# Last attention group reordered, and routing weights carried in the rows, in a gated cross-attention and mixture-of-experts block

## The chip, the cores and the metric

The kernel runs on one core of a Trainium2 chip. The metric is the device time of one execution in microseconds (us). TensorE is called PE, VectorE DVE, ScalarE ACT, GpSimd POOL and SyncE SP. A matrix product has its weights loaded first (PEld) and then streams (PE). PE, DVE, ACT, POOL and SP each run their own instruction list in order; semaphores connect them.

## The reference, cut to what matters

```python
# x: (32, 64, 128)   ctx: (32, 64, 128)   16 heads of 64   8 experts of 512   top 2
x = x + tanh(g_xattn) * attention(ctx, layernorm(x))   # softmax over ctx and x tokens, padding masked
xn = layernorm(x)                                      # 2048 tokens of 128
p = softmax(xn @ gate_w.T);  p2, idx = top_k(p, 2);  p2 = p2 / sum(p2)
out = 0
for k in range(2):
    eid, ew = idx[:, k], p2[:, k]
    pos = running count of earlier tokens with the same expert in choice k
    valid = pos < 320                                  # the capacity
    disp[eid, pos] += xn where valid                   # (8, 320, 128)
    y = (silu(disp @ wi_gate.T) * (disp @ wi_up.T)) @ wo.T    # per expert
    out += ew * y[eid, pos] where valid
x = x + tanh(g_ffn) * out
```

## The kernel before, in words

**Attention.** The 32 batches go in 8 groups of 4. A group has 8 slots, one for each of its 8 units (a half of the heads of one batch). In the slot of unit u, PE makes the scores of u (`scores`), turns the probabilities of unit u-1 (`transpose_probs`) and multiplies unit u-2 with its tokens (`mix`, bank `pxb`). DVE takes the row maximum of the next unit's scores (`row_max`), ACT takes the exponentials (`softmax`), POOL divides (`normalise`). Full fp32 accuracy comes from splitting numbers in two parts: ACT writes the rounded part (`probs_round`, `px_round`, `weights_round`), DVE the rest (`probs_rest`, `px_rest`, `weights_rest`), and a product is three matmuls (`product`, L837). The output projection of group g-1 is spread over the slots of group g in pieces of heads (`out_heads`, three matmuls a head; `HEADS_OF_SLOT_LAST` for the last group).

**Routing of a finished group.** `copy_y`, `transpose_y`, `residual` (DVE), `token_rstd` (POOL), `token_norm` (DVE), `transpose_xn`, `copy_xnt` (ACT), `route_logits` (PE), `route` (DVE, top two experts), `positions` (PE, six small matmuls that count earlier tokens), `place` (DVE, computes the slot), then `scatter`: POOL sends four sets of 128 rows to the table `x_slots` in HBM by indirect DMA. All intermediate products of this chain use one PSUM bank, `r_bank` ("rb"). In the last group (group 7, where `more` is false) the routing of group 5 runs and that of group 6 begins; the rest of group 6 and all of group 7 follow after the slots. "Last group" below always means group 7; its unit numbers are 56 to 63.

**Weights.** Each of the 8 experts has three matrices that PE turns (`turn_weights`, 4 transposes each), ACT rounds and DVE subtracts: 24 turns t = 0 to 23 in the order `W_TURNS`, in four banks in rotation, all after the last group. They share the engines' lists with what is left of the routing, in an order written out by hand.

**Experts.** SP loads the rows of an expert from `x_slots` (`load_inputs`), PE turns them (`turn`, L1064), and eight units of gate, up and down products follow. `turn_back` and DVE's `copy_rows` (L1401) bring the result to token rows, and POOL sends them by indirect DMA to `y_tokens`, those of the last expert to `y_late` (L614).

**The end.** SP and ACT load both choices of every token (`pick`, L327) and the late rows (`load_late`, L331). ACT scales the second choice, DVE multiplies the first by its weight and adds x (L1440), POOL adds the two for three quarters of the tokens and DVE for one (L648, L1445), DVE adds the late rows times their weight (L1455), and SP stores four quarters (L440). The routing weights are kept on chip in `wts_all` and `wts_late`, which POOL fills in `count_tokens`.

Of the kernel before, what the change touches and what calls it, by code (L numbers as in the profile page):

```python
# [36 lines left out]
ROW = D + 1  # L37
# [10 lines left out]
HEADS_OF_SLOT_LAST = {0: (0, 3), 1: (3, 6), 2: (6, 8), 3: (8, 11), 4: (11, 14), 5: (14, 16)}  # L48
assert ROWS % P == 0 and CAP <= 512 and NG % 2 == 0


def flamingo_block(nc, x, ctx_in, mask, g_xattn, g_ffn, g1, b1, g2, b2, Wq, Wkv, Wout,
# [7 lines left out]
    with ExitStack() as ctx:  # L60
# [77 lines left out]
        wts_g = sb("wts_g", [P, TC, TOP_K])  # L138
        wts_all = sb("wts_all", [P, NT, TOP_K])
        wts_late = sb("wts_late", [P, NT, TOP_K])  # L140
        wt_late = sb("wt_late", [P, NT])
        row_i = sb("row_i", [P, 2, SC], U32)

# [89 lines left out]
        gap_done, ratio_done, wts_done = sem("gap_done"), sem("ratio_done"), sem("wts_done")  # L233
        onehot_done, pos_done, counts_step = sem("onehot_done"), sem("pos_done"), sem("counts_step")
        slot_done = sem("slot_done")
        x1_stored, in_x1, wts_kept = [sem("x1_stored0"), sem("x1_stored1")], sem("in_x1"), sem("wts_kept")
# [11 lines left out]
        late_empty, late_sent, late_kept = sem("late_empty"), sem("late_sent"), sem("late_kept")  # L248
        late_in = [sem(f"late_in{r}") for r in range(4)]
        late_weighed = sem("late_weighed")  # L250
        first_part_done, second_part_done = sem("first_part_done"), sem("second_part_done")
        both_done, last_both_done = sem("both_done"), sem("last_both_done")
        final_done, stored = sem("final_done"), sem("stored")
# [29 lines left out]
        W_BANK = (sc_bank[0], q_bank[0], sc_bank[1], q_bank[1])  # L283
# [20 lines left out]
        def turned_into(part, p, j):  # L304

            return xe_t[:, p, part, 0:512] if j == 0 else xe_t[:, p, part, 512:ROWS]

# [22 lines left out]
        def load_late(eng, r):  # L330
            eng.dma_start(pairs(late[:, 4 * r:4 * r + 4]), pairs_of_rows(y_late[r * 512:(r + 1) * 512, :])  # L331
                          ).then_inc(late_in[r], 16)

        @block.sync
        def _(sp):
# [26 lines left out]
            for n in range(2, 5):  # L362
# [4 lines left out]
                if n == 2:  # L367
                    sp.wait_ge(empty_ready, 2)
# [69 lines left out]
            for r in range(4):  # L438
                sp.wait_ge(final_done, 4 * r + 4)
                sp.dma_start(pairs_of_rows(out_flat[r * 512:(r + 1) * 512, :]), pairs(part[:, 4 * r:4 * r + 4])  # L440
                             ).then_inc(stored, 16)
# [4 lines left out]
        def _(pool):  # L446
# [8 lines left out]
            for s in (wts_kept, late_kept, counts_step, y_copied):  # L455
                pool.sem_inc(s, 1)
# [26 lines left out]
            pool.memset(empty[:, D:ROW], EMPTY).then_inc(empty_ready, 1)  # L483
# [67 lines left out]
            def count_tokens(n):  # L551
                pool.wait_ge(pos_done, n + 1)
                for c in range(TC):
# [3 lines left out]
                pool.wait_ge(wts_done, n + 1)  # L557
                apart(pool)
                pool.tensor_tensor(wts_late[:, bass.ds(n * TC, TC), :], wts_g[:],
                                   onehot[:, :, E - 1].rearrange("p (c k) -> p c k", k=TOP_K), ALU.mult  # L560
                                   ).then_inc(late_kept, 1)
                pool.tensor_copy(wts_all[:, bass.ds(n * TC, TC), :], wts_g[:]).then_inc(wts_kept, 1)
# [12 lines left out]
            def group(g, h, p, y, tail, ln, more):  # L575
                for i in range(HALVES):
# [67 lines left out]
            for r in range(3):  # L644
                quarter = slice(4 * r, 4 * r + 4)
                pool.wait_ge(first_part_done, 4 * r + 4)
                pool.wait_ge(second_part_done, 4 * r + 4)
                pool.tensor_tensor(part[:, quarter], part[:, quarter], y_pick[:, 1, quarter], ALU.add  # L648
                                   ).then_inc(both_done, 1)
# [832 lines left out]
```

## Time and profile before

| | |
|---|---|
| Median of 3 runs | 418.23 us (417.2 to 418.42) |
| The profiled execution's own time | 417.49 us |
| Its span in the trace | 415.7 us |
| PE busy | 377.0 us, 91% of the span |
| DVE busy | 304.6 us, 73% |
| ACT busy | 296.2 us, 71% |
| POOL busy | 204.2 us, 49% |

The 1.79 us between the span and the profiled execution's own time lie around the traced instructions. Times in the trace are counted from the start of the span. The last group's slots begin at 236.0 us, its last unit's second product ends at 272 us, the first expert starts at 300.1 us, PE finishes at 396.3 us, and the last store lands at the end of the span.

### The profile page before, as it was taken

The page shows a single profiled execution, that of the slowest core. Times are in us where ns is not written, and L with a number is a line of the kernel's source. Part 1 is how long each engine was busy: PE and PEld are TensorE (multiplying, and loading weights), DVE is VectorE, ACT ScalarE, POOL GpSimd, SP SyncE. Part 2 cuts the span into 40 slices and gives each one's busy share as a digit, 9 for nine tenths or more (in the row PEclk, how much of TensorE's full clock was granted, in tenths as well). Part 3 has the DMA queues.
Part 4 walks back from the last instruction along what each step waited for, and adds up shares of the span by engine and source line. Part 5 has one row for each costly group of instructions (what it writes and reads, how often), then busy time and mean ns, then how long its engine had stood idle before and what let it go on. Part 6 is the DMA issues. An engine that isn't in the chain of part 4 may idle for free.

```text
span 415.7 us, 8891 instructions
## 1 busy us (share of the span) xinstructions
PE 377.0 (91%) x2830; PEld 346.3 (83%) x2830; DVE 304.6 (73%) x827; ACT 296.2 (71%) x962; POOL 204.2 (49%) x267
## 2 busy tenths in 40 slices
PE   7989899999999999999999999887799999999900
PEld 7977789899899889889889878676699998999900
DVE  2537667778878878888876776868777776777757
ACT  3669888888888888888888867646666666666540
POOL 5435525445674674764772653635103443455471
PEclk9999999999999999999999999996999999999975
DMA  6369000021143142130030030054501111220076
GB/s 188 104 130 154 27 0 2 25 73 45 39 122 96 45 134 75 44 107 13 13 102 14 16 114 2 14 156 149 179 0 48 51 55 51 60 64 27 20 228 203
DMA packets 38581, 31.06 MB, mean 75 GB/s; under 512 B 2952, under 2 KB 34961, under 8 KB 38544
## 3 DMA queue, kind: packets, MB, share of 16 engines
q1 hardware_dynamic: 34304, 24.82, 22.3%
q0 software_dynamic: 2304, 4.20, 3.1%
q10 hardware_dynamic: 1936, 1.58, 1.2%
q8 instruction: 19, 0.31, 0.3%
q14 instruction: 18, 0.15, 0.1%
HBM read 18.51 MB, written 12.62 MB: 75 GB/s over the span
## 4 chain that ended last, share of the span: by engine, by line
PE 72%; DVE 10%; POOL 5%; issue 5%; DMA 4%; ACT 3%; POOLq 0%; DVEq 0%; ACTq 0%; SPq 0%
PE q L837 14%; PE pxb L837 12%; PE sc L928 12%; PE yb L837 11%; PE tr L937 6%; PE sc L837 6%; DMA xe<-x_slots 2%; POOL probs L534 2%; DVE px L1182 2%; DVE part L1440 2%; PE sc L924 2%; PE q L880 1%; DMA y_pick<-y_tokens 1%; PE tr L1064 1%; PE rb L851 1%
## 5 line engine op out<-in xcount | busy, mean ns | idle before, releaser
L706 ACT ACTIVATE probs<-sc,neg_max 128x128 f32<-128x128 f32 x256 | 90.6, 366 | 33.6 <-DVE neg_max L1226 32.0
L534 POOL TENSOR_TENSOR probs<-probs,rsums 128x512 f32<-128x512 f32 x64 | 66.7, 1043 | 50.6 <-DVE rsums L1231 50.5
L618 POOL DMA_INDIRECT y_tokens<-ye,row_i x35 | 37.1, 1060 | 64.0 <-DMA y_tokens<-ye,row_i 23.4
L928 PE MATMUL sc<-XT,q 128*128 128x128 f32 x512 | 67.6, 275 | 0.0
L928 PEld LDWEIGHTS sc<-XT,q 128*128 128x128 f32 x512 | 62.7, 193 | 0.1
L837 PE MATMUL pxb<-probs_t,X 128*128 128x512 f32 x192 | 60.3, 422 | 2.0 <-DVE px L1182 1.9
L1226 DVE TENSOR_REDUCE neg_max<-sc 128x4 f32<-128x512 f32 x64 | 44.2, 691 | 21.8 <-PE sc L928 16.6
L837 PE MATMUL q<-lat_t,A 128*128 128x256 f32 x360 | 57.0, 295 | 1.1 <-DVE lat_t L1182 0.9
L837 PE MATMUL yb<-px,Bw 128*128 128x256 f32 x384 | 56.8, 286 | 0.7 <-ACT yt L723 0.5
L1182 DVE TENSOR_TENSOR probs_t<-tr,probs_t 128x512 fp32r<-128x512 f32 x64 | 43.9, 686 | 12.9 <-ACT probs_t L714 11.7
L706 ACT ACTIVATION_READ_ACCUMULATOR probs<-sc,neg_max 128x1 f32 x256 | 52.1, 204 | 0.0
L802 ACT ACTIVATE silu<-sc 128x320 f32<-128x320 f32 x64 | 28.0, 438 | 33.5 <-PE q L837 33.4
L837 PEld LDWEIGHTS yb<-px,Bw 128*128 128x128 f32 x384 | 50.0, 191 | 1.1 <-issue 0.7
L837 PEld LDWEIGHTS q<-lat_t,A 128*128 128x128 f32 x360 | 46.5, 190 | 1.5 <-DVE lat_t L1182 1.2
L1407 DVE TENSOR_TENSOR hid_full<-silu,q 128x320 f32<-128x320 f32 x64 | 31.2, 487 | 22.3 <-ACT silu L802 22.2
L1182 DVE TENSOR_TENSOR px<-pxb,px 128x512 fp32r<-128x512 f32 x64 | 43.6, 681 | 1.9 <-ACT px L719 1.9
L719 ACT CAST px<-pxb 128x512 fp32r<-128x512 f32 x64 | 38.5, 602 | 5.6 <-PE pxb L837 3.2
L937 PE MATMUL tr<-ident,probs 128*128 128x128 f32 x256 | 39.3, 276 | 3.5 <-POOL probs L534 3.2
L837 PE MATMUL sc<-xe_t,ewt 128*128 128x320 f32 x192 | 41.0, 322 | 0.5 <-DVE xe_t L1182 0.3
L837 PE MATMUL q<-xe_t,ewt 128*128 128x320 f32 x192 | 38.5, 309 | 0.0
L714 ACT CAST probs_t<-tr 128x512 fp32r<-128x512 f32 x64 | 37.9, 593 | 0.7 <-PE tr L937 0.5
L571 POOL DMA_INDIRECT x_slots<-xn,slot x32 | 32.5, 1014 | 11.5 <-issue 7.9
(191 smaller groups left out, 724.9 us busy)
## 6 DMA issues: line engine op xcount, KB each, us to landing
x_slots<-empty SPq DMA_DIRECT2D x1, 2580.0 KB, 16.9
xe<-x_slots SPq DMA_DIRECT2D x8, 322.5 KB, 3.6
y_tokens<-empty SPq DMA_DIRECT2D x2, 1024.0 KB, 6.5
ew_early<-in_L_ffn_wi_gate_dram SPq DMA_DIRECT2D x5, 256.0 KB, 2.9
ew_early<-in_L_ffn_wi_up_dram SPq DMA_DIRECT2D x5, 256.0 KB, 3.3
ew_early<-in_L_ffn_wo_dram SPq DMA_DIRECT2D x5, 256.0 KB, 4.1
tok<-in_ctx_dram SPq DMA_DIRECT2D x8, 128.0 KB
tok<-in_x_dram SPq DMA_DIRECT2D x8, 128.0 KB
```

What stands on the lines that cost most here:

```text
L534: pool.tensor_tensor(probs[:, i % 2], probs[:, i % 2], rsums[:, i % 2].unsqueeze(2).broadcast_to((P, PAIRS, P)), ALU.mult).then_inc(norm_d ...
L571: pool.indirect_dma_start(x_slots, bass.IndirectOffsetOnAxis(slot[:, p, i:i + 1], 0), xn[:, p, c], None, bounds_check=SLOTS - 1, oob_is_er ...
L618: pool.indirect_dma_start(y_tokens, bass.IndirectOffsetOnAxis(row_i[:, p, c:c + 1], 0), ye[:, p, c], None, bounds_check=TOP_K * N - 1, oob ...
L706: act.activation(probs[:, r, j], sc_bank[r][:, j * P:(j + 1) * P], ACT.Exp, bias=neg_max[:, r, j:j + 1], accum_out=sums[:, r, j:j + 1]).th ...
L714: act.copy(probs_t[:, i % 2, 0], tr_bank[:]).then_inc(tr_hi, 1)
L719: act.copy(flat(px[:, p, 0, b, 8 * hf:8 * hf + 8]), px_bank[:]).then_inc(px_hi, 1)
L837: mm = pe.matmul(o, w(a), v(b), start=start and t == 0, stop=stop and t == 2, **kw)
L928: mm = pe.matmul(s[:, j], flat(q[:, p, b, h:h + 2]), XT[:, p, b], start=False, stop=j == PAIRS - 1, skip_group_check=True)
L937: mm = pe.transpose(tr_bank[:, j * P:(j + 1) * P], probs[:, i % 2, j], ident[:])
L1182: dve.tensor_tensor(out_lo, full, hi.bitcast(F32), ALU.subtract).then_inc(done, 1)
L1226: dve.tensor_reduce(neg_max[:, i % 2], sc_bank[i % 2][:].rearrange("p (j k) -> p j k", j=PAIRS), AX_X, ALU.max, negate=True).then_inc(max_ ...
L1407: dve.tensor_tensor(hid_full[:, u % 4], silu[:, u % 2], q_bank[u % 2][:, 0:CAP], ALU.mult).then_inc(hid_done, 1)
```

## The change: what it does

1. **Routing of group 6 ahead, in its own bank.** In the last group the 16 heads of group 6's output projection stand in slots 0, 1, 3 and 4 (3, 5, 4 and 4 heads) where they stood in slots 0 to 5 (3, 3, 2, 3, 3, 2). `copy_y` of group 6 moves from slot 5 to 4, `transpose_y` and `residual` from slot 6 to 5, `token_norm` from 7 to 6, and `transpose_xn`, `copy_xnt` and `route` into slot 7 or right behind it. The chain of group 6 uses bank q1 (`chain_bank`), so `transpose_y` waits no more for `place` of group 5.
2. **Positions of group 5 behind the mix.** They stand at the end of slot 4 where they stood in slot 5 between scores and heads; `place` of group 5 moves from slot 5 to 4.
3. **The last mix has its own bank** (sc0), so it does not wait for `px_rest` of the mix before it.
4. **Four weight turns moved.** Turns 0 and 1 go into slots 2 and 6 of the last group (PE, ACT and DVE). The last two (22 and 23) get banks of their own, `pxb` and `yb`; their rounding and their rest stand behind those of the first expert's rows, and the first `down` waits for them.
5. **Routing weights travel with the rows.** A row of `x_slots` has 131 numbers where it had 129: the two weights (times tanh of the gate) are written into `xn` by `place` and scattered with it. For each expert DVE takes them out of the loaded rows (two copies of 64x5) and `copy_rows` multiplies by them where it copied. `wts_all`, `wts_late`, POOL's two instructions for them in each group, and their semaphores go.
6. **The end in whole quarters.** DVE makes eight additions of 128x512 (first choice plus x, plus second choice) and three for the late rows; POOL makes one, for quarter 2, which ACT stores. ACT's 16 scalings, DVE's 32 instructions of 128x128 and POOL's three additions go.

The core of the diff:

```diff
-ROW = D + 1
+ROW = D + 1 + TOP_K
-HEADS_OF_SLOT_LAST = {0: (0, 3), 1: (3, 6), 2: (6, 8), 3: (8, 11), 4: (11, 14), 5: (14, 16)}
+HEADS_OF_SLOT_LAST = {0: (0, 3), 1: (3, 8), 3: (8, 12), 4: (12, 16)}
+        W_SLOTS = (2, 6)
+        W_PARKED = 2
+        LAST_MIX_BANK = sc_bank[0]
+        def mix_bank(v):
+            return LAST_MIX_BANK if isinstance(v, int) and v == LAST - 1 else px_bank
+        def chain_bank(n):
+            return q_bank[1] if isinstance(n, int) and n == NG - 2 else r_bank
...
 # PE, in group()
+                    if not more and i == 5:
+                        pe.wait_ge(q_copied, NG * 8)
+                        transpose_y(g - 1)
+                    if not more and i in W_SLOTS:
+                        turn_weights(W_SLOTS.index(i))
+                    if not more and i == 7:
+                        out_heads(g, p, 0, HEADS // 4)
...
-                    if tail and i == 5:
+                    if tail and more and i == 5:
                         positions(g - 2)
...
-                    if not more and i == 6:
-                        pe.wait_ge(slot_done, g - 1)
-                        transpose_y(g - 1)
+                    if not more and i == 4:
+                        positions(g - 2)
                     if not more and i == 7:
-                        out_heads(g, p, 0, HEADS // 4)
+                        transpose_xn(g - 1, 1 - p)
...
 # PE, before the first expert
             turn(0, 0, 0, 1)
             turn(0, 0, 1, 1)
+            pe.wait_ge(w_lo, 3 * E - W_PARKED - 3)
             for _ in range(10):
-                pe.transpose(px_bank[:, 0:P], ident[:], ident[:])
+                pe.transpose(q_bank[1][:, 0:P], ident[:], ident[:])
...
 # POOL, in group()
-                    if tail and i == 6:
-                        scatter(g - 2, p, 0)
                     if not more and i == 6:
                         token_rstd(g - 1)
                         number_tokens(g - 1, 1 - p)
+                    if tail and i == 6:
+                        scatter(g - 2, p, 0)
...
 # DVE, in group()
+                    if not more and i == 5:
+                        residual(g - 1, 1 - p, NG // 2 - 1)
                     if not more and i == 6:
-                        residual(g - 1, 1 - p, NG // 2 - 1)
+                        token_norm(g - 1, 1 - p)
+                    if not more and i in W_SLOTS:
+                        weights_rest(W_SLOTS.index(i))
                     if not more and i == 7:
-                        token_norm(g - 1, 1 - p)
+                        route(g - 1)
...
-                    if tail and i == 5:
+                    if tail and i == (5 if more else 4):
                         place(g - 2, p)
...
 # DVE, place()
-                dve.tensor_scalar(wts_g[:], wts[:], tanhs[:, 1:2], None, ALU.mult).then_inc(wts_done, 1)
+                     dve.tensor_scalar(xn[:, p, :, D + 1:ROW], wts[:], tanhs[:, 1:2], None, ALU.mult))
...
 # DVE, copy_rows() and expert()
-                dve.tensor_copy(dst, r_bank[:, 0:dst.shape[1]]).then_inc(ye_copied, 1)
+                dve.tensor_tensor(ye[:, p, rows], r_bank[:, 0:count * D].rearrange("p (c d) -> p c d", d=D),
+                                  row_w[:, p, rows].unsqueeze(2).broadcast_to((P, count, D)), ALU.mult
+                                  ).then_inc(ye_copied, 1)
...
+                dve.tensor_copy(row_w[0:S, p], xe[0:S, p, :, D + 1])
+                dve.tensor_copy(row_w[S:P, p], xe[S:P, p, :, D + 2])
...
 # the end: DVE, then POOL
+                dve.tensor_tensor(part[:, quarter(r)], y_pick[:, 0, quarter(r)], x1_all[:, quarter(r)], ALU.add
+                                  ).then_inc(first_part_done, 1)
+                dve.wait_ge(picked[1][r], 16)
+                dve.wait_ge(first_part_done, r + 1)
+                dve.tensor_tensor(part[:, quarter(r)], part[:, quarter(r)], y_pick[:, 1, quarter(r)], ALU.add
+                                  ).then_inc(second_part_done, 1)
+            dve.wait_ge(second_part_done, 4)
+            for r in LAST_SUMS:          # (0, 1, 3)
+                dve.wait_ge(late_in[r], 16)
+                dve.tensor_tensor(part[:, quarter(r)], part[:, quarter(r)], late[:, quarter(r)], ALU.add
+                                  ).then_inc(final_done, 1)
+            pool.wait_ge(second_part_done, 3)
+            pool.wait_ge(late_in[2], 16)
+            pool.tensor_tensor(part[:, third], part[:, third], late[:, third], ALU.add).then_inc(third_done, 1)
```

**PE, slots 4 and 5 of the last group.** Names: sc the scores, yb the output projection's bank, tr the turned probabilities, pxb the mix, rb the routing bank. Before:

```order
L837 MATMUL yb<-px,Bw 128x256 x9
L937 MATMUL tr<-ident,probs 128x128 [waits tr_lo,norm_done]
L937 MATMUL tr<-ident,probs 128x128 x3
L837 MATMUL pxb<-probs_t,X 128x512 [waits px_lo,tr_lo]
L837 MATMUL pxb<-probs_t,X 128x512 x2
L924 MATMUL sc<-mask_g,first_row 128x4x64 [waits exp_done]
L928 MATMUL sc<-XT,q 128x128 x4
L990 MATMUL rb<-onehot,before 128x16 [waits counts_step,onehot_done]
```

and now:

```order
L849 MATMUL yb<-px,Bw 128x256 x12
L949 MATMUL tr<-ident,probs 128x128 [waits tr_lo,norm_done]
L949 MATMUL tr<-ident,probs 128x128 x3
L849 MATMUL pxb<-probs_t,X 128x512 [waits px_lo,tr_lo]
L849 MATMUL pxb<-probs_t,X 128x512 x2
L1002 MATMUL rb<-onehot,before 128x16 [waits counts_step,onehot_done]
L1002 MATMUL rb<-onehot,before 128x16
L1003 MATMUL rb<-counts,ones 128x16
L1002 MATMUL rb<-onehot,upto 128x16
```

Slot 4 has one head (three matmuls) more, and the positions, which wait for `onehot_done`, now stand ahead of the next scores.

**POOL, from slot 6 of the last group.** probs is the division of a unit's probabilities, t_var and t_rstd are `token_rstd`, x_slots the scatter. Before:

```order
L534 TENSOR_TENSOR probs<-probs,rsums 128x512 [waits recip_done]
L571 DMA x_slots<-xn,slot 5120x129 [waits slot_done]
L571 DMA x_slots<-xn,slot 5120x129
L541 TENSOR_SCALAR t_var<-t_moments 128x2 [waits t_stats_step]
L543 TENSOR_TENSOR t_rstd<-t_var,minus_half 128x2 [waits t_rstd_step]
L549 COPY xn<-token_f 128x2 [waits xn_free]
```

and now:

```order
L553 TENSOR_TENSOR probs<-probs,rsums 128x512 [waits recip_done,counts_step]
L560 TENSOR_SCALAR t_var<-t_moments 128x2 [waits t_stats_step]
L562 TENSOR_TENSOR t_rstd<-t_var,minus_half 128x2 [waits t_rstd_step]
L568 COPY xn<-token_f 128x2 [waits xn_free]
L584 DMA x_slots<-xn,slot 5120x131 [waits slot_done]
L584 DMA x_slots<-xn,slot 5120x131
```

`token_rstd` of group 6 stands ahead of the scatter of group 5; the division of the last unit stands behind both, as before.

**DVE, the end of the program.** y_pick holds the two choices, x_all the residual, late the late rows. Before:

```order
L1440 SCALAR_TENSOR_TENSOR part<-y_pick,wts_all,x_all 128x128 [waits picked0_3]
L1440 SCALAR_TENSOR_TENSOR part<-y_pick,wts_all,x_all 128x128 x3
L1445 TENSOR_TENSOR part<-part,y_pick 128x512 [waits second_part_done,first_part_done]
L1455 SCALAR_TENSOR_TENSOR part<-late,wt_late,part 128x128 [waits late_in0,both_done,late_weighed]
L1455 SCALAR_TENSOR_TENSOR part<-late,wt_late,part 128x128 x3
L1455 SCALAR_TENSOR_TENSOR part<-late,wt_late,part 128x128 [waits late_in1,both_done]
```

and now:

```order
L1466 TENSOR_TENSOR part<-y_pick,x_all 128x512 [waits picked0_3]
L1470 TENSOR_TENSOR part<-part,y_pick 128x512 [waits first_part_done,picked1_3]
L1475 TENSOR_TENSOR part<-part,late 128x512 [waits late_in0,second_part_done]
L1475 TENSOR_TENSOR part<-part,late 128x512 [waits late_in1]
L1475 TENSOR_TENSOR part<-part,late 128x512 [waits late_in3]
```

Each quarter's four instructions of 128x128 became one of 128x512, DVE no longer waits for POOL's sums, and quarter 2 is POOL's.

## Rows read from the trace of the kernel before

**Rows 1.** The page: busy time, share of the span and instructions of each engine.

```profile
PE 377.0 (91%) x2830; PEld 346.3 (83%) x2830; DVE 304.6 (73%) x827; ACT 296.2 (71%) x962; POOL 204.2 (49%) x267
```

**Rows 2.** Timeline, last group: start us, duration us, engine, line, operation [idle before <-releaser].

```profile
256.72 0.68 DVE L1182 TENSOR_TENSOR px<-pxb,px 128x512 fp32r<-128x512 f32 x1
...
256.84 0.37 ACT L706 ACTIVATE probs<-sc,neg_max 128x128 f32<-128x128 f32 x1 [0.85 <-DVE neg_max L1226]
...
257.54 0.94 PE L837 MATMUL pxb<-probs_t,X 128*128 128x512 f32 x3
...
258.44 1.06 PE L928 MATMUL sc<-XT,q 128*128 128x128 f32 x8
...
259.54 0.69 DVE L1226 TENSOR_REDUCE neg_max<-sc 128x4 f32<-128x512 f32 x1
```

**Rows 3.** Timeline, last group, where instructions are added or moved.

```profile
246.49 0.66 PE L937 MATMUL tr<-ident,probs 128*128 128x128 f32 x4 [0.94 <-POOL probs L534]
...
252.41 1.32 PE L837 MATMUL yb<-px,Bw 128*128 128x256 f32 x9
...
260.74 0.18 DVE L1304 TENSOR_TENSOR placed<-rb,onehot 128x32 f32<-128x32 f32 x1
...
262.15 0.44 PE L967 MATMUL rb<-ident,yt 128*128 128x128 f32 x2 [0.24 <-DVE slot L1315]
```

**Rows 4.** Timeline, from the last mix to the first expert's rows.

```profile
271.24 0.86 PE L837 MATMUL pxb<-probs_t,X 128*128 128x512 f32 x3
...
272.75 0.69 DVE L1182 TENSOR_TENSOR px<-pxb,px 128x512 fp32r<-128x512 f32 x1 [1.43 <-ACT px L719]
...
279.18 0.25 DVE L1252 BATCH_NORM_AGGREGATE t_moments<-t_stats 128x2 f32<-128x6 f32 x2 [0.15 <-DVE t_stats L1248]
...
279.29 0.97 POOL L571 DMA_INDIRECT x_slots<-xn,slot  x1 [0.30 <-issue]
...
280.29 0.25 POOL L541 TENSOR_SCALAR t_var<-t_moments 128x2 f32<-128x2 f32 x1
...
281.38 0.60 DVE L1258 TENSOR_SCALAR xn<-x,t_moments,t_rstd 128x128 f32<-128x128 f32 x2 [0.18 <-POOL t_rstd L543]
...
297.00 0.68 DVE L1182 TENSOR_TENSOR ewt<-q,ewt 128x512 fp32r<-128x512 f32 x1
...
297.95 0.63 PE L1064 MATMUL tr<-ident,xe 128*128 128x128 f32 x4 [1.95 <-DMA xe<-x_slots]
```

**Rows 5.** Windows: stretch, length, busy us (instructions) of PE, PEld, DVE, ACT, POOL, granted clock, DMA share, GB/s.

```profile
283.00:284.00 1.00, 1.00 (x9) 1.00 (x10) 0.44 (x4) 0.37 (x1) 0.95 (x1) 0.88 1.01 360
...
290.00:291.00 1.00, 1.00 (x8) 1.00 (x7) 0.70 (x2) 0.70 (x3) 0.87 (x1) 0.71 0.19 62
...
296.00:297.00 1.00, 0.00 (x0) 0.00 (x0) 1.00 (x3) 0.61 (x2) 0.00 (x0) 1.00 0.90 328
```

**Rows 6.** The tile xe (an expert's rows), all eight loads together.

```profile
DMA to landing us min/median/max: 3.0/3.6/5.2
```

**Rows 7.** Timeline, PE alone, the fifth expert.

```profile
352.04 0.63 PE L1064 MATMUL tr<-ident,xe 128*128 128x128 f32 x4 [0.97 <-DMA xe<-x_slots]
```

**Rows 8.** The tile late (the late rows), all four loads together.

```profile
DMA to landing us min/median/max: 3.5/4.4/5.0
```

**Rows 9.** Timeline, the end of the program.

```profile
399.09 1.14 DVE L1440 SCALAR_TENSOR_TENSOR part<-y_pick,wts_all,x_all 128x128 f32<-128x128 f32 x4 [2.08 <-DMA y_pick<-y_tokens]
...
400.89 7.04 DVE L1440 SCALAR_TENSOR_TENSOR part<-y_pick,wts_all,x_all 128x128 f32<-128x128 f32 x12 [0.66 <-DMA y_pick<-y_tokens]
...
401.85 1.28 POOL L648 TENSOR_TENSOR part<-part,y_pick 128x512 f32<-128x512 f32 x1
...
404.83 0.88 SPq L331 DMA_DIRECT2D late<-y_late  x2
...
407.97 0.69 DVE L1445 TENSOR_TENSOR part<-part,y_pick 128x512 f32<-128x512 f32 x1
408.82 4.29 DVE L1455 SCALAR_TENSOR_TENSOR part<-late,wt_late,part 128x128 f32<-128x128 f32 x16 [0.16 <-issue]
```

More of the change, by code:

```diff
@@ L437, in _ @@
                 load_late(sp, r)
[L438 to L441, printed above, removed]
+            for done, r in enumerate(LAST_SUMS):
+                sp.wait_ge(final_done, done + 1)
+                store(sp, r)
             sp.wait_ge(stored, 64)
@@ L451, in const @@
                 count[0] += 1
[L455 removed]
+            for s in (counts_step, y_copied):
                 pool.sem_inc(s, 1)
@@ L642, in _ @@
             send_piece(E - 1, 1, 1)
[L644 to L649, printed above, removed]
+            third = slice(8, 12)
+            pool.wait_ge(second_part_done, 3)
+            pool.wait_ge(late_in[2], 16)
+            pool.tensor_tensor(part[:, third], part[:, third], late[:, third], ALU.add).then_inc(third_done, 1)
         @block.scalar
@@ L787, in _ @@
             turn_round(0, 0, 1)
+            for t in range(3 * E - W_PARKED, 3 * E):
+                weights_round(t)
             def hid_round(e, u):
@@ L820, in _ @@
             pick(act, 1)
-            act.wait_ge(wts_kept, NG + 1)
-            for r in range(4):
-                act.wait_ge(picked[1][r], 16)
-                for c in range(4 * r, 4 * r + 4):
-                    act.activation(y_pick[:, 1, c], y_pick[:, 1, c], ACT.Copy, scale=wts_all[:, c, 1:2]
-                                   ).then_inc(second_part_done, 1)
             act.wait_ge(late_sent, 16 * SC)
@@ L829, in _ @@
                 load_late(act, r)
+            act.wait_ge(third_done, 1)
+            store(act, 2)
         @block.tensor
@@ L992, in positions, with turn_weights @@
                 mm.then_inc(pos_done, 1)
+            def turn_weights(t):
+                e, j = W_TURNS[t]
+                if bank_used_by(t) is not None:
+                    pe.wait_ge(w_lo, bank_used_by(t) + 1)
+                if j == 0:
+                    pe.wait_ge(in_ew[e], 48)
+                for c in range(FC):
+                    mm = pe.transpose(W_BANK[t][:, c * P:(c + 1) * P], raw_weights(e)[:, j, c], ident[:])
+                mm.then_inc(w_turned, 1)
             def group(g, h, p, y, tail, ln, more):
@@ L1006, in group @@
                         transpose_xn(g - 2, p)
+                    if not more and i == 5:
[3 more added lines that the diff above has]
+                        turn_weights(W_SLOTS.index(i))
+                    if not more and i == 7:
+                        out_heads(g, p, 0, HEADS // 4)
                     if ln and i == 7:
@@ L1392, in _ @@
             turn_rest(0, 0, 1)
+            for t in range(3 * E - W_PARKED, 3 * E):
+                weights_rest(t)
             def hidden_rest(e, u):
```

194 lines of the change are left out of this document (83 added, 111 removed).

## The prediction

> **What bounds the kernel now.** First the page: PE is busy 91% of the span [rows 1], so the three places where PE doesn't set the time are where this change can act. I read the timeline of each.
>
> *The last group.* Two rings turn together there. PE's ring: `px_rest` at 256.72, the next mix at 257.54 (it waits for that rest, one bank), the next scores at 258.44, the row maximum at 259.54 [rows 2]. From 256.72 to 259.54 is 2.82 us, and the next `px_rest` comes 0.61 us behind the maximum (256.11 to 256.72 in the slot before): 3.43 us. The other ring is ACT and DVE: exponentials at 256.84, behind the maximum, and their successors wait for the maximum at 259.54, which ends 260.23: 3.4 us as well. So an insert on PE between the scores and the mix, or on DVE ahead of the maximum, costs time once its slack is gone. ACT's slack is the 0.85 us idle in [rows 2]. PE's: nine matmuls of a projection (1.32 us) stand in slot 4 with the next mix just in time; each further head of three matmuls costs 3 x 1.32 / 9 = 0.44 us.
>
> *From the last mix to the first expert.* One chain: mix of unit 63 at 271.24, its rest at 272.75, the projection, group 7's statistics at 279.18, POOL's `t_var` at 280.29, `token_norm` at 281.38, routing, scatter, the load of the first rows, their transposes at 297.95 behind 1.95 us of idle PE [rows 4]. The 24 weight turns run beside it; their last rest starts at 297.00 and ends 297.68, only 0.27 us ahead of those transposes. Two paths of equal length: shortening the weights alone gives nothing.
>
> *The end.* DVE works from 400.89 to 408.8 and on to 408.82 + 4.29 = 413.11; the span ends 2.6 us later, with the last store [rows 9]. DVE sets this end, not the loads.
>
> **The last group, part by part.** All against the profiled execution's own clock.
>
> Slot 1 has 15 matmuls where it had 9: +0.83 us. In slot 2 the turned probabilities already waited 0.94 us for POOL [rows 3], and turn 0 (0.6 us of PE) takes the place of 6 matmuls of about equal length, so only some 0.2 us of it is left. Slot 3 has 12 for 9: +0.4. Slot 4 has 12 for 9, and the positions ahead of the scores of slot 5, whose first must wait for the onehot of `route`: +0.4 again, of which part is hidden; I carry +1.0 us at the scores of slot 5. `place` takes 260.74 to 262.15, 1.4 us [rows 3]; DVE's idle time in a slot is 1.0 us, so 0.4 of it shows, once, before and after. In slot 6 the transposes of group 6 no longer wait for `place` (that wait ended at 262.15 [rows 3] and pushed the scores of slot 7 by 0.7 us); this gives back 0.6, leaving +0.4 at the scores of unit 63. Turn 1 and its rounding fit (ACT has 0.85 us of idle per slot [rows 2]).
>
> In slot 7 DVE does more than it did: `residual` (1.3 us, now in slot 5) delays the reciprocal of unit 62 by 0.3 us, POOL's `token_rstd` and scatter follow, and the division of unit 63 comes 0.8 us late; then `route` of group 6 holds DVE ahead of the rest of unit 63's probabilities. The last mix, which needs that rest, loses its other wait (its own bank), and one weight turn of 0.4 us is before it as it was. I get +0.7 us for it, 271.9 for 271.24 [rows 4], and the same for its rest, the projection and `copy_y`.
>
> Behind it the chain gains something: in the row at 279.18 the statistics are done at 279.43, but POOL is in a scatter of group 6 that starts 279.29 and lasts 0.97 us, so `t_var` starts at 280.29 [rows 4], 0.86 us late. `place` of group 6 now ends before the projection does, its first two scatters are sent 1.5 us ahead of the statistics, and this wait goes: 0.7 - 0.86 = -0.1 us at `t_var`. What is late next is DVE: two weight rests of 0.6 us stand between the statistics and `token_norm`, which then starts at about 0.0 to +0.6 us against 281.38. I take +0.3 us at the first expert's rows. Bounds: every insert hidden and the POOL wait gained, -0.9 us; nothing absorbed (0.83 + 0.44 + 0.44 + 0.6 of a turn), +2.2 us less 0.86, so +1.4 us.
>
> The weights are off this path now: two turns done earlier and two parked, 4 x 0.6 = 2.4 us less ahead of the first product, so their last rest ends about 295.5 to 296.5. Parked turns cost nothing if ACT and DVE have room behind the first rows: before, DVE is idle 1.6 us there and ACT 1.9 us, and two rests or roundings take 1.2 us. Without that cover: +1.2 us at most.
>
> **The experts.** Two extra copies of 64x5 per expert. Back-to-back instructions of this size in `place` stand about 0.08 us apart, so 0.16 us, inside the 0.35 us for which DVE waits for the next silu: nothing on PE. But they stand ahead of `rows_done`, for which SP waits before it loads the next rows, and a load lands 3.0 to 5.2 us after its issue, 3.6 in the middle [rows 6]. One of the eight held PE: 0.97 us at 352.04 [rows 7]. That one costs 0.16 us more, and rows longer by 2 in 129 (1.6%) add 0.05: +0.2 us. Bounds: 0 and 6 x 0.2 = +1.2 us. `copy_rows` with a factor reads the same PSUM elements in the same pass; the trace has no such instruction, but DVE's other two-input instructions from PSUM are as fast as its copy of their size, so 0, with -0.1 and +0.3 us on the last expert's two pieces as its bounds. POOL's two lost instructions (0.4 us a group) had idle time around them: 0, at best -0.5 us over six groups.
>
> **The end.** The late loads are issued at 404.83 in both kernels (the sending of the last rows and the picks don't change) and land 3.5 to 5.0 us later [rows 8, 9]: 408.3 to about 409.5. Before them DVE needs 8 x 0.65 = 5.2 us from 399.1, which waiting for the picks stretches to about 406; it is free when the late rows land. Then three additions of 0.69 us (the row at 407.97 is one) and one of POOL's, 1.28 us [rows 9]. Can they overlap? Twelve of DVE's instructions took 7.04 us where four took 1.14, so 12 would take 3.4: the other 3.6 us are close to POOL's three additions, 3 x 1.28 = 3.8. In the trace they exclude each other. So from the second landing at 409.3: two more of DVE's and POOL's in series end at 409.3 + 1.4 + 1.3 = 412.0; with full overlap at 410.7. Behind it a store as before, 2.6 us, or four stores close together, which the queues must drain; I take an end of 414.1 for 415.7, -1.6 us. Bounds: -1.1 (series) and -2.3 (overlap, and stores just behind each other).
>
> The Trainium skill, SBUF — State Buffer, "Who interferes with whom", says that VectorE with two SBUF inputs and GpSimd lock one port pair in turn, and that the second one blocks fully. The trace agrees (7.04 us for 12). By that rule alone the end would be the serial bound, 414.6; the sum would then be 0.5 us higher than mine.
>
> **The sum.** +0.3 + 0.2 - 1.6 = -1.1 us: 417.49 - 1.1 = 416.4 us for an execution like the profiled one. That one lies 0.74 us under the median of the runs shown (418.23), so the median should be about 417.1 us, 0.27% less.
>
> **Rivals.**
>
> *The last group's inserts are hidden (faster, 415.9 us).* For it: DVE and ACT idle in every slot, POOL's 0.86 us wait goes, and the slot with a 0.68 us stall loses it. Against it: both rings have no slack on the stretches where the heads and positions stand. It gives -0.9 at the first expert for +0.3: 417.1 - 1.2 = 415.9 us.
>
> *The inserts cost in full and the end is serial (no change, 418.6 us).* For it: 15 matmuls, a `place` and a `route` in slots whose period is already the sum of the ring. +1.4 for +0.3 and -1.2 for -1.6: 417.1 + 1.5 = 418.6 us.
>
> *PE's clock falls before the first expert (slower, 420 us).* Place: the wait for the first rows. The granted clock was down to 0.88 in 283 to 284, behind a stretch of scattered transposes, then at half speed, 1.2 GHz, and back in 290 to 291 (0.71) [rows 5], about 6.8 us in all. It cost nothing, since DVE set the pace. Before the first expert PE is idle for 1.95 us, and the clock stays at 2.4 GHz (1.00 in 296 to 297 [rows 5]). Now PE is done with its turns earlier, so this idle time grows to 2.6 to 3.4 us with little work ahead of it. If the clock falls there and comes back as late as before, 4 to 6.8 us from 300 on run at half speed and lose 2.0 to 3.4 us. It decides as soon as the clock falls in that idle time; in its 1.95 us before, it did not. 417.1 + 2.9 = 420.0 us. Against it: the ten transposes behind the first rows are still there, and two idle microseconds in 278.4 to 280.1 had no effect at once.
>
> The Trainium skill, TensorE: Matmul & The Clock Gate, "Part 4: PE-mode transpose", says that transposes don't count as PE work for the clock as matmuls do. The trace does not agree: from 288 to 290.3 PE did nothing but transposes and the clock rose. By the rule the clock would not have risen before 300, and this rival would have been visible before the change.
>
> *The change doesn't do what it says* can be left out for the order of instructions, which stands in the lists; as to time, it would be that neither the chain nor the end moves: 418.2 us, inside the second rival.
>
> **Chances.** Forecast 0.43 (its own range 416.0 to 418.3); hidden inserts 0.22; full cost 0.17; clock 0.18. A measurement of this kernel tells 0.3% from no change: below 416.98 is faster, above 419.48 slower. Faster: 0.19 of the forecast and 0.21 of the hidden case, 0.40. Slower: 0.14 of the clock, 0.07 of full cost, 0.02 of the forecast, 0.23. The same: 0.37. The range for 8 in 10 is 415.0 to 420.0: below it lie the end with full overlap on top of hidden inserts, above it a clock that comes back late.
>
> **What would show it.** In the changed profile: (1) the last mix of unit 63 at 271.9 (right from 271.3 to 272.6); (2) `t_var` of group 7 directly behind the statistics, without a wait for a scatter; (3) PE's transposes of the first rows between 297.1 and 299.4, still waiting for the load, the last rest ahead of them done before 297; (4) granted clock 1.00 from 296 to 310; (5) the PE idle before an expert's transposes at most 1.3 us, in one or two experts; (6) DVE's last addition or POOL's at 411 to 412.2 less the shift, and the span's end 2.6 us behind it. The forecast is wrong if the first expert starts more than 1.5 us away from 300.1, if the clock row shows 0.5 behind 297, or if the end behind PE's last work is shorter by less than 1 or by more than 2.5 us.

## The result: slower by 0.55%

The changed kernel took 419.83 us (median of 18 executions, 418.12 to 421.91) where the kernel before, on the same chip, took 417.37 us (18 executions, 416.0 to 418.99). The ratio is 1.0055, with a 95% interval of 1.0037 to 1.0072. The forecast was 417.1 us, 0.27% less than the 418.23 us that it started from. The two profiled executions differ by 1.5 us, the medians by 2.5 us: what follows accounts for the 1.5 us, and the clock of the other executions comes at the end.

The profiled execution of the changed kernel took 419.02 us and has a span of 417.2 us, 1.5 us more than before.

```profile
PE 375.2 (90%) x2830; PEld 346.9 (83%) x2830; DVE 301.0 (72%) x820; ACT 290.5 (70%) x946; POOL 198.9 (48%) x250
```

This is the busy line of its page. Against [rows 1] PE has 1.8 us less work, DVE 3.6 us, ACT 5.7 us and POOL 5.3 us, and the program is longer. So the loss is a wait, and the question is where.

### Up to the end: 0.75 us gained

The timeline of the changed kernel, from the last mix to the first expert's rows (start us, duration us, engine, line, operation, idle time before it and its releaser), answers to [rows 4]:

```profile
271.87 0.94 PE L849 MATMUL sc<-probs_t,X 128*128 128x512 f32 x3
...
273.47 0.69 DVE L1201 TENSOR_TENSOR px<-sc,px 128x512 fp32r<-128x512 f32 x1 [1.20 <-ACT px L730]
...
279.63 0.25 DVE L1271 BATCH_NORM_AGGREGATE t_moments<-t_stats 128x2 f32<-128x6 f32 x2 [0.15 <-DVE t_stats L1267]
...
280.08 0.22 POOL L560 TENSOR_SCALAR t_var<-t_moments 128x2 f32<-128x2 f32 x1 [1.36 <-DVE t_moments L1271]
...
281.14 0.60 DVE L1277 TENSOR_SCALAR xn<-x,t_moments,t_rstd 128x128 f32<-128x128 f32 x2
...
297.83 0.63 PE L1082 MATMUL tr<-ident,xe 128*128 128x128 f32 x4 [1.83 <-DMA xe<-x_slots]
```

The last mix starts at 271.87 (271.24 before), and POOL is free when the statistics are done: `t_var` starts 0.20 us behind them, with 1.36 us of idle time before it, where it stood behind a scatter for 0.86 us. The first expert's rows are turned at 297.83, 0.12 us earlier than before.

The clock, by windows (stretch, length, busy us and instructions of PE, PEld, DVE, ACT and POOL, granted clock, DMA share, GB/s), answers to [rows 5]:

```profile
283.00:284.00 1.00, 1.00 (x7) 1.00 (x6) 0.58 (x1) 0.39 (x1) 0.79 (x1) 0.50 0.96 335
290.00:291.00 1.00, 1.00 (x6) 1.00 (x5) 0.84 (x2) 0.58 (x1) 0.69 (x2) 0.50 0.10 31
296.00:297.00 1.00, 0.00 (x1) 0.00 (x0) 0.81 (x2) 0.00 (x0) 0.00 (x0) 1.00 0.70 257
```

It falls to half speed earlier than before and comes back later (0.50 in both of the first two rows, 0.88 and 0.71 before), 10.2 us in all where it was 6.8 us. In this profile it is up in 296 to 297.

Of the experts' loads one still holds PE, for 0.31 us at 351.20, where [rows 7] had 0.97 us. PE's closing instruction starts at 395.04, beside its last three matmuls, whose records end 0.55 us later, and in the kernel before at 395.79: 0.75 us gained, where the forecast had 0.5 us lost. Below, this start is called the end of PE's program.

### The end: 2.3 us more behind PE's last work

The timeline of the last sums and stores, POOL's, DVE's and those of the two queues, answers to [rows 9]:

```profile
404.57 0.88 SPq L344 DMA_DIRECT2D late<-y_late  x2
...
408.19 1.29 DVE L1475 TENSOR_TENSOR part<-part,late 128x512 f32<-128x512 f32 x2 [2.86 <-DMA late<-y_late]
...
408.91 3.05 SPq L350 DMA_DIRECT2D out_dram<-part  x3
...
409.75 1.26 POOL L660 TENSOR_TENSOR part<-part,late 128x512 f32<-128x512 f32 x1 [8.52 <-DMA late<-y_late]
...
410.09 1.47 DVE L1475 TENSOR_TENSOR part<-part,late 128x512 f32<-128x512 f32 x1 [0.61 <-DMA late<-y_late]
...
411.04 0.39 ACTq L350 DMA_DIRECT2D out_dram<-part  x1
```

The last sum ends at 410.09 + 1.47 = 411.56, 1.55 us earlier than the 413.11 of before. But the span ends at 417.2, 5.65 us behind it, where it was 2.6 us. The chain of waits doesn't show why: its last row is the same sum at 410.09. What SP waited for from 400 on says more (engine and line, what for, us in total, times, longest):

```profile
SPq L60 <- PEq L60: 3.0, 1, 3.0
SPq L60 <- DMA out_dram<-part: 2.0, 1, 2.0
```

Line 60 is the program's end, where all engines meet. The store takes 2.0 us to land, as it should. Then SP waits 3.0 us more, and in the kernel before only 0.2 us, with the same name behind the arrow. That name, PE's sequencer, is the releaser that the view inferred, and PE had been done for some 20 us. The engines' own records name another one. POOL closes its program with a flush, an instruction DRAIN, which no busy time counts. Its record starts while POOL's last work still runs, so what is read here is its end. From the records of both kernels (us from the span's start):

```
            POOL's last instruction ends   POOL's flush ends   SP's wait for the stores ends   span ends
before      407.26                         413.24              415.32                          415.67
changed     411.01                         416.99              414.02                          417.21
```

In both kernels the flush ends 5.98 us behind POOL's last instruction. Before, that was 2.1 us ahead of the stores' end and cost nothing. The change gave POOL a sum that starts at 409.75, so now the flush ends 2.97 us behind the stores, and everybody waits for it: in both kernels the semaphore on which SP, ACT, DVE and PE wait at the end is set by POOL, behind its flush (at 417.11, and at 415.56 before, there 0.1 us behind SP).

### The profile page after: what moved, and what is told of

The parts are those of the page before. It is cut to its first block, busy times and chain, and to the rows that moved or that the text cites. A ratio compares the mean times of both kernels' runs of the same rounds, so it can differ in the third digit from the quotient of the medians.

```text
span 417.2 us, 8828 instructions
## 1 busy us (share of the span) xinstructions
PE 375.2 (90%) x2830; PEld 346.9 (83%) x2830; DVE 301.0 (72%) x820; ACT 290.5 (70%) x946; POOL 198.9 (48%) x250
## 4 chain that ended last, share of the span: by engine, by line
PE 71%; DVE 8%; DMA 6%; POOL 5%; issue 4%; ACT 2%; ACTq 1%; SPq 1%; POOLq 0%; DVEq 0%
PE q L849 14%; PE pxb L849 12%; PE yb L849 11%; PE sc L940 11%; PE sc L849 7%; PE tr L949 6%; POOL probs L553 2%; DVE px L1201 2%; DMA xe<-x_slots 2%; PE sc L936 2%; DMA late<-y_late 1%; DMA wkv_sb<-in_L_xattn_Wkv_dram 1%; PE rb L1147 1%; DMA y_late<-ye,row_i 1%; PE tr L1082 1%
## 5 line engine op out<-in xcount | busy, mean ns | idle before, releaser
L849 PE MATMUL pxb<-probs_t,X 128*128 128x512 f32 x189 | 59.4, 422 | 2.7 <-DVE px L1201 2.7
```

The costliest lines, as they stand in the source:

```text
L849: mm = pe.matmul(o, w(a), v(b), start=start and t == 0, stop=stop and t == 2, **kw)
```

## The experiments

Theory 1: POOL's flush of 5.98 us behind its last instruction sets the end. Theory 2: something else at the program's end does, as TensorE's sequencer. Theory 3: the new order of the last group costs the time. Ratios are to the kernel before, in executions on the same chip.

**The third quarter's last sum on DVE.** An edit of the changed kernel at the end alone; ACT still stores that quarter and SP the other three:

```diff
-        LAST_SUMS = (0, 1, 3)
+        LAST_SUMS = (0, 1, 2, 3)
...
-                sp.wait_ge(final_done, done + 1)
-                store(sp, r)
+                if r != 2:
+                    sp.wait_ge(final_done, done + 1)
+                    store(sp, r)
...
-            third = slice(8, 12)
-            pool.wait_ge(second_part_done, 3)
-            pool.wait_ge(late_in[2], 16)
-            pool.tensor_tensor(part[:, third], part[:, third], late[:, third], ALU.add).then_inc(third_done, 1)
...
-            act.wait_ge(third_done, 1)
+            act.wait_ge(final_done, 3)
```

> The changed kernel, but the last sum of the third quarter goes to VectorE as well, so POOL's last instruction is the sending of rows at 400.1. Theory 1 (POOL's flush at the program's end takes 5.98 us behind its last instruction, in both kernels: 407.26 to 413.24 before, 411.01 to 416.99 after): the flush is over near 407 to 408 and the program ends with its last store, about 413.4 on the span, 3.7 us earlier than after; ratio to before 0.996 to 0.998. It also frees VectorE of the lock, so the last sum takes 0.69 us and not 1.47. Theory 2 (TensorE's sequencer is late at the end, as the row of waits says): the 3.0 us stay, the span ends near 416.4, ratio 1.003 to 1.005. Theory 3 (the last group's order costs the time): as theory 2.

Measured: 415.78 us, ratio 0.9963 (0.994 to 0.9986). Of this kernel's trace, DVE's last sums:

```profile
408.07 1.29 DVE L1472 TENSOR_TENSOR part<-part,late 128x512 f32<-128x512 f32 x2 [2.57 <-DMA late<-y_late]
409.56 1.29 DVE L1472 TENSOR_TENSOR part<-part,late 128x512 f32<-128x512 f32 x2 [0.19 <-DMA late<-y_late]
```

and SP's waits:

```profile
SPq L60 <- DMA out_dram<-part: 2.0, 1, 2.0
SPq L60 <- PEq L60: 0.2, 1, 0.2
```

The 3.0 us are 0.2 us again, and the last sum takes 0.68 us (two, overlapping, in 1.29 us), not 1.47 us. The span is 413.6 us, 3.6 us less than the changed kernel's. The flush ends at 407.95 here, 5.3 us ahead of the stores. One sum moved to the other engine turns 0.55% slower into 0.4% faster. Theories 2 and 3 fall: PE's program and the order of the last group are the same in both.

**The same, and one tiny instruction of POOL.**

```diff
+            pool.wait_ge(late_in[2], 16)
+            pool.memset(empty[:, 0:1], 0.0).then_inc(third_done, 1)
```

> As the run with all four sums on VectorE, and POOL sets one column of 128 rows (128x1) when the third quarter's late rows are there (409.7). Theory 1: the 5.98 us follow a small instruction too, the flush ends near 415.8 and the span at 416.0, 2.5 us later than without the tiny instruction; ratio to before 1.002 to 1.004. If the flush grows with the size of what POOL did, or belongs to the lock, the time is that of the run without it, 0.996 to 0.998. Theory 2: no difference between the two runs.

Measured: 418.92 us, ratio 1.0026 (1.0 to 1.0051), 3.1 us more than without it. POOL's timeline, and SP's wait behind it:

```profile
410.53 0.10 POOL L659 MEMSET empty<- 128x1 f32 x1 [8.15 <-DMA late<-y_late]
```

```profile
SPq L60 <- PEq L60: 2.4, 1, 2.4
```

The instruction takes 0.10 us and ends at 410.63, the flush ends at 416.61: 5.98 us again. So the price doesn't depend on the size of what POOL did, nor on a lock between the engines, since DVE's sums take 1.29 us for two here as well.

**The kernel before, and one tiny instruction of POOL.**

```diff
+            pool.wait_ge(final_done, 12)
+            pool.memset(empty[:, 0:1], 0.0).then_inc(both_done, 1)
```

> The kernel before, and POOL sets one column of 128 rows (128x1) once VectorE has done 12 of its 16 last sums (412.1 in the profile before). Theory 1 (POOL's flush takes 5.98 us behind its last instruction): the flush ends near 412.2 + 6.0 = 418.2 and the program 2.6 to 2.8 us later than before: ratio 1.006 to 1.007. Theory 2 (something else of the changed kernel's end): no change, 0.999 to 1.001.

Measured: 420.29 us, ratio 1.0069 (1.0043 to 1.0095), at the upper end of what theory 1 expected. POOL's timeline, and SP's waits behind it:

```profile
411.66 0.10 POOL L651 MEMSET empty<- 128x1 f32 x1 [4.61 <-DVE part L1457]
```

```profile
SPq L60 <- PEq L60: 2.9, 1, 2.9
SPq L60 <- DMA out_dram<-part: 1.8, 1, 1.8
```

A tenth of a microsecond of work, off every path by the views, makes the kernel before 2.5 us longer. This is the loss of the changed kernel put into the kernel before by itself.

**The two halves of the change.** First the new order of the last group alone (parts 1 to 4 of the change), then the weights in the rows and the new end alone (parts 5 and 6, with POOL's sum). Their diffs are the parts of the change as shown.

> The kernel before with the new order of the last group alone; the weights stay out of the rows and the end is the old one. Theory 1: the stages up to TensorE's last matmul give what the two traces show, 0.1 us at the first expert and at most 0.7 us at the last matmul, and the end is VectorE's as before with POOL's flush covered: ratio 0.998 to 1.000. Theory 3 (the inserts cost in full and the weights' part hides it): ratio 1.002 to 1.004.

> The kernel before with the weights in the rows and the new end (with POOL's sum of the third quarter), and the old order of the last group. Theory 1: TensorE's last matmul 0 to 0.7 us later than in the changed kernel, the last store lands near 414, and POOL's flush ends the program 6.0 us behind its sum, near 417.5: ratio 1.005 to 1.008. Theory 2: the 3.0 us come from where TensorE's program ends, which is another place here: 1.000 or 1.006, either way. Theory 3: 0.996 to 0.998.

Measured: the order alone 417.97 us, ratio 0.9993 (0.9963 to 1.0022); weights and end alone 418.66 us, ratio 1.0036 (1.0009 to 1.0062). The loss is in the second half. In its trace POOL's flush ends at 416.15, 5.98 us behind POOL's sum and 3.0 us behind the stores. The interval of 1.0036 reaches into the expected 1.005 to 1.008, its middle lies below: PE's program was over at 394.56 there, 0.5 us earlier than in the changed kernel, where the expectation had it later.

**The second half with four sums on DVE.** The same edit as in the first experiment, in the kernel with the old order of the last group. Theory 4 is a new one: in four profiles of the runs so far the new order was in the kernel, and in three of them the clock fell ahead of the first expert; with the old order it hadn't.

> Weights in the rows and the new end with all four last sums on VectorE, the last group in its old order. Theory 1 with the order neutral: as the changed kernel with four sums on VectorE, 0.9963. Theory 4 (the new order of the last group lets TensorE's clock fall ahead of the first expert in some executions, and that costs about 1 us): 0.9935 to 0.996, 0.3 to 1.2 us below 415.8, with a clock of 1.00 from 297 to 306.

Measured: 415.9 us, ratio 0.9959 (0.9939 to 0.9979), and the clock fell in this profile too, with the old order. Its windows, behind the arrival of the first rows:

```profile
297.00:298.00 1.00, 0.00 (x0) 0.00 (x0) 1.00 (x3) 0.26 (x1) 0.00 (x0) 1.00 0.98 300
298.00:299.00 1.00, 0.72 (x6) 0.75 (x7) 0.31 (x1) 0.00 (x0) 0.00 (x0) 0.85 0.67 155
299.00:300.00 1.00, 1.00 (x6) 1.00 (x5) 0.37 (x1) 0.75 (x2) 0.00 (x0) 0.50 1.07 375
```

So the fall doesn't need the new order, which was a miss in my theory 4; the time says nothing between the theories, since 0.9959 lies within what theory 4 expected and 0.04% from what theory 1 did. Whether the new order makes the fall more frequent is open: among all nine profiles of kernels without the work for PE that is added below, it is there in four of five with the new order and in one of four with the old. What stays is that PE stands idle for 1.65 to 2.3 us ahead of the first rows in each kernel shown so far but one (0.82 us, the kernel before with the tiny instruction), and that in some executions the clock is at half speed just behind it.

**Transposes in that idle time.** The changed kernel with four sums on DVE, and work for PE that nobody reads:

```diff
             pe.wait_ge(slot_done, NG)
+            pe.wait_ge(w_lo, 3 * E - W_PARKED - 3)
+            for _ in range(12):
+                pe.transpose(q_bank[1][:, 0:P], ident[:], ident[:])
             turn(0, 0, 0, 1)
```

> The changed kernel with four sums on VectorE, and twelve transposes more (0.11 us each, 1.3 us) in TensorE's idle time ahead of the first expert's rows. Theory 4, if transposes keep the clock up: granted clock 1.00 from 297 to 306, the first product not later than in the run without them, ratio 0.993 to 0.996. If transposes don't keep it up: 0.996, as without. If the clock there isn't set by what TensorE does in that idle time: 0.996 too.

And six matmuls in place of the twelve transposes:

```diff
+            for _ in range(6):
+                pe.matmul(q_bank[1][:, 0:P], ident[:], ident[:], start=True, stop=True)
```

> As the run before, with six matmuls of 128 columns in that idle time and no transposes. Theory 4, if matmuls keep the clock up: clock 1.00 from 297 to 306 and 0.993 to 0.996. If the clock there isn't set by that idle time: 0.996.

Measured: with twelve transposes 414.11 us, ratio 0.9929 (0.9902 to 0.9955); with six matmuls 415.1 us, ratio 0.9946 (0.9923 to 0.9969). The windows of the kernel with the transposes:

```profile
297.00:298.00 1.00, 0.23 (x3) 0.00 (x0) 0.00 (x0) 0.00 (x0) 0.00 (x0) 1.00 0.87 189
298.00:299.00 1.00, 0.00 (x0) 0.00 (x0) 0.00 (x0) 0.00 (x0) 0.00 (x0) 1.00 1.03 385
299.00:300.00 1.00, 0.95 (x9) 0.95 (x10) 0.00 (x0) 0.26 (x1) 0.00 (x0) 1.00 0.82 265
300.00:301.00 1.00, 0.91 (x9) 0.67 (x7) 0.64 (x2) 1.00 (x4) 0.00 (x0) 1.00 0.95 274
```

The rows came late in this execution and PE was idle for 1.82 us all the same, but the clock stayed at 1.00. The kernel without the added work (415.78 us) had run on another chip. To see whether the gain was scatter, four kernels ran side by side:

> The changed kernel with four sums on VectorE once more, beside the next three on one chip. 0.996, and in part of the executions TensorE's clock falls ahead of the first expert.

> The same with the twelve transposes ahead of the first rows, once more. Theory 4 (the idle time ahead of the first rows lets the clock fall, and transposes keep it up): 0.3 to 0.4% less than the run without them, near 0.993. If the first result was scatter: 0.996.

> Old order of the last group, weights in the rows, four sums on VectorE, and twelve transposes ahead of the first rows. If the order of the last group gives or costs nothing: as the new order with the twelve transposes, 0.993. If the new order costs what the profiles without the clock's fall show (last matmul 0.5 us later than in the old order): 0.2% less than that, 0.991. If it gives something: over 0.994.

> The kernel before with the twelve transposes alone. Its profile had the clock at 1.00 there. If the clock falls in part of its executions too: 0.996 to 0.998. If it never falls there: 1.000, or 1.001 to 1.003 where the transposes hold up the first rows.

| Kernel | us | ratio (95%) |
|---|---|---|
| changed, four sums on DVE | 415.59 | 0.9953 (0.9931 to 0.9976) |
| the same, twelve transposes | 414.24 | 0.9933 (0.9909 to 0.9957) |
| old order, weights in rows, four sums on DVE, twelve transposes | 415.36 | 0.9949 (0.9927 to 0.9971) |
| before, twelve transposes | 416.62 | 0.9984 (0.9963 to 1.0005) |

By the ratios, the twelve transposes gave 0.34% in the first pair (two chips) and 0.20% in the second (one chip, 415.59 to 414.24 us; 0.3 to 0.4% was expected), 0.10% with the old order of the last group (two chips), and 0.16% in the kernel before. The sign is the same in all four, but the intervals of each pair overlap, and that of the kernel before reaches 1.

Of the fourteen profiles, nine are of kernels without added work for PE, the two compared among them: in five of these the clock fell between 298 and 303. With the added work it was 1.00 there in all five. That could still be chance: five falls spread at random over fourteen profiles miss the last five once in sixteen times. And in four of the five PE's idle time ahead of the rows was only 0.87 to 1.17 us. From the first product to the end of PE's program took 94.5 to 94.6 us in those five, and 94.8 to 96.2 us in the nine. The longest of these with the clock up come from the kernel before and from it with the tiny instruction (95.7 and 95.8 us), and there a load of rows held PE, as in [rows 7]; so it did, for 0.90 us, in the longest of all, which has the new order alone. So the transposes gave 0.1 to 0.3%, clear of the noise in no single pair, and that the clock is the reason is likely but not shown.

With the transposes the new order of the last group is ahead of the old one by 1.1 us on one chip (0.9949 is what I had expected if it gives something), but their intervals overlap, and the other pairs give 0.04% against it (four sums on DVE), 0.07% for it (the order alone) and 0.19% against it (POOL's sum kept). Its worth stays open.

The best version is the changed kernel with all four last sums on DVE and the twelve transposes: 0.9929 and 0.9933, 0.7% faster than the kernel before, and 1.2% faster than the changed one.

## Why the prediction was wrong

Point by point, by its own list:

1. *The last mix at 271.9.* Right: 271.87.
2. *`t_var` directly behind the statistics.* Right: at 280.08, behind 279.63 + 0.25.
3. *The first rows' transposes between 297.1 and 299.4, waiting for the load.* Right: 297.83, behind 1.83 us of idle time. The sum had +0.3 us, it was -0.1. The delay of the last mix had shrunk to 0.45 us at the statistics, and the wait for POOL that went was worth 0.66 us, so `token_norm` came 0.24 us earlier (281.14 for 281.38). The two weight rests that I feared ahead of it were done at 281.05, before POOL's `t_rstd` at 281.10.
4. *Clock 1.00 from 296 to 310.* Right in this profile. The rival of the falling clock was no rival but a partner: in other kernels with the same idle time ahead of the first rows it fell in part of the profiles. I priced it at 2.0 to 3.4 us. Where it fell and no load held PE, the stretch from the first product to PE's end took 95.1 to 95.7 us for 94.5, so 0.6 to 1.2 us, and the ten transposes before the first product up to 0.8 us more.
5. *One or two waits for an expert's rows, at most 1.3 us.* Right: one, 0.31 us. The term was +0.2 us; here the wait was 0.66 us shorter than before, a gain (the loads' median was 3.4 us for 3.6).
6. *The last addition ends at 411 to 412.2, the span 2.6 us behind it.* The first half is right, 411.56. The second half is the step that failed. The forecast's own sign said it too: the end behind PE's last work was to be 1 to 2.5 us shorter, and it was 2.3 us longer.

The step reads "Behind it a store as before, 2.6 us". The store did take that: it was issued at 411.6, and SP's wait for it ended at 414.02, which is 2.46 us behind the sum. What I took for the length of the tail was the length of one of two tails that run side by side, the stores and POOL's flush. I carried the 2.6 us over as a constant, though the change moved POOL's last instruction from 407.26 to 411.01, and asked only what POOL's sum does to DVE. With POOL's sum ending at 411.0, as it did and as the forecast's own span of 410.7 to 412.0 had it, the second tail ends at 411.0 + 6.0 + 0.2 = 417.2 instead of 414.1: +1.5 us for the span and not -1.6.

That 419.83 us lies close to the 420.0 us of the rival with the falling clock is luck: the profile has its clock at 1.00 from 292 to 397, and the loss stands behind PE's last work, where that rival had none.

Nothing in the views of the kernel before shows the flush as busy time or as a wait, and no rival had it. My bounds for the end, -1.1 and -2.3 us, were bounds on the sums alone. (The last late rows landed at 410.07 and not by 409.5: 404.83 + 5.0 of [rows 8] is 409.8, which I had cut short.) The end deserved a bound on the other side, because the 2.6 us were a length that I had read and not explained.

*The lock between DVE and POOL.* The sums ran beside each other in part: POOL's took 1.26 us, and DVE's that started 0.34 us behind it took 1.47 us where it takes 0.69 us alone, 0.78 us more. It ended 0.55 us behind POOL's, so the serial case was nearly the right one for this pair. The Trainium skill, SBUF — State Buffer, "Who interferes with whom", says that the two engines hold one port pair in turn; the trace agrees, and the same sum took 0.68 us once POOL's was gone. Giving the sum to POOL gained nothing even without the flush: DVE's last sum ended 16.5 us behind the end of PE's program, and 15.6 us with all four sums on DVE.

*Transposes and the clock.* The forecast weighed a rule of the Trainium skill, TensorE: Matmul & The Clock Gate, "Part 4: PE-mode transpose", that transposes don't count as work for the clock. The profile of the changed kernel disagrees once more: from 288.20 on PE did nothing but transposes, and at 291.8 the clock rose from 0.50 to 1.00, as PE's timeline and two windows show:

```profile
288.20 1.97 PE L1013 MATMUL sc<-ident,ew_late 128*128 128x128 f32 x8 [1.31 <-DVE ewt L1201]
289.96 1.91 PE L1013 MATMUL q<-ident,ew_late 128*128 128x128 f32 x8
291.67 1.10 PE L1013 MATMUL sc<-ident,ew_late 128*128 128x128 f32 x8
...
291.00:292.00 1.00, 1.00 (x8) 1.00 (x7) 0.84 (x2) 0.67 (x2) 0.93 (x1) 0.61 0.19 63
292.00:293.00 1.00, 1.00 (x12) 0.96 (x9) 0.84 (x2) 1.00 (x3) 0.77 (x1) 1.00 0.21 67
```

The four profiles with twelve transposes added, all at 1.00 behind them, point the same way, but as said they could be chance.

## What to carry to other kernels

The last microseconds of a program are several tails side by side, one for each engine. For a change that moves any engine's last instruction, list for each engine when its last instruction ends and what follows up to the common end, and take the latest. Here POOL's flush ends 6 us behind whatever it does last, and the last store lands 2 to 2.5 us behind the last sum. So in this program nothing belongs on POOL in the last 4 us before the last store is issued; give it to DVE, whatever the balance of busy time says. And where a wait's releaser has long been idle, look for the one that isn't shown before you believe the name.

## What the runs showed that I had not expected

- POOL's closing flush ends 5.96 to 5.98 us behind its last instruction in eleven of the fourteen profiles, be that a sum of 128x512, one column of 128 rows, or the sending of rows; in the other three, all behind a sending of rows, it took 6.06 to 6.28 us. What it does in that time the records don't say, and whether a program without any sending of rows has it was not tried. DVE's own closing instruction was over with its last sum.
- In traces with the same stages, the clock fell behind the idle time ahead of the first rows in some executions and not in others, with PE idle for 0.8 to 2.0 us where it stayed up and for 1.65 to 2.3 us where it fell. With twelve transposes of 0.11 us ahead it stayed up in all four profiles, once with 1.82 us of idle time behind them.
- The clock differs from execution to execution, and the time with it. In the changed kernel the mean granted clock of an execution was 0.965 to 0.967 in the four fastest (418.12 to 418.83 us) and 0.953 and 0.957 in the two slowest (421.91 and 421.33 us). The kernels with the new order of the last group have the lower mean: 0.962 (changed) for 0.970 (the same with the old order), 0.965 (the order alone) for 0.971 (before), 0.967 and 0.969 (four sums on DVE) for 0.973. Part of that is the longer stretch at half speed, from 281.6 to 291.8 in the changed kernel and from 283.4 to 286.8 in the same with the old order. Which of these differences costs time was not separated; it may be the 1 us by which the medians differ more than the profiles.
